# Turning the states of a graph network by VectorE and DRAM transfers in place of TensorE

## The diff under test

For 48 of the 50 tiles of the first two passes (all but each pass's last), `y` is no longer transposed by TensorE. ScalarE applies ReLU in place on `y`; VectorE transposes it within blocks of 32x32 into `y_flip`; SyncE stores `y_flip` to DRAM, waits for the store, and loads `h_t` by four transfers that put the blocks in their places in runs of 32 numbers. The products of these tiles stand at the twenty-first step of the next aggregation, in place of the thirteenth. `y` has one buffer in place of two.

```diff
+            def by_dma(i):
+                return TILES <= i < AGGS and i % TILES != TILES - 1
 # SyncE
+            def move_flips(i):
+                n = flips_to(i)
+                sp.wait_ge(s_h, n)
+                if n > 2:
+                    sp.wait_ge(s_fld[n % 2], flips_loaded(n - 2))
+                sp.dma_start(flips[n % 2, :, :], y_flip[:, :]).then_inc(s_fst, 16)
+                sp.wait_ge(s_fst, flips_stored(n))
+                sp.wait_ge(s_ps, i - 1)
+                blocks = flips[n % 2, :, :].rearrange("(g r) (c q e) -> q r c g e", g=4, c=KC, q=4)
+                for q in range(4):
+                    sp.dma_start(h_t[i % 2][32 * q:32 * q + 32, :, :].rearrange("r c (g e) -> r c g e", g=4), blocks[q]).then_inc(s_fld[n % 2], 16)
...
+                if k and by_dma(k + TILES - 1):
+                    move_flips(k + TILES - 1)
                 if not first_tile(k) and ps < 2:
                     store_state(k + TILES - 1)
 # TensorE
+                if a == 0 and by_dma(i):
+                    n = flips_to(i)
+                    pe.wait_ge(s_fld[n % 2], flips_loaded(n))
+                elif a == 0:
+                    pe.wait_ge(s_ht, i + 1)
...
-                        if a == 6:
+                        if a == 6 and not by_dma(i):
                             transpose_y(i)
-                        if a == 12:
+                        if a == (20 if by_dma(i) else 12):
                             product(i, 0)
                             product(i, 1)
 # ScalarE
+                if k and by_dma(i):
+                    act.wait_ge(s_y, k)
+                    act.activation(y[0:TN, :], y[0:TN, :], ACT.Relu).then_inc(s_ht, 1)
 # VectorE
+            def flip(i):
+                n = flips_to(i)
+                dve.wait_ge(s_ht, i + 1)
+                if n > 1:
+                    dve.wait_ge(s_fst, flips_stored(n - 1))
+                dve.transpose(y_flip[:, :], y[:, :]).then_inc(s_h, 1)
...
                 if k:
                     mean_plus_state(k - 1)
+                if k and by_dma(i):
+                    flip(i)
```

More of the change, by code:

```diff
@@ L104, in gnn_kernel @@
     states = nc.dram_tensor("states", [AGGS * P, D], F32).ap()
+    flips = nc.dram_tensor("flips", [2, P, D], F32).ap()
     degrees = nc.dram_tensor("degrees", [N], F32).ap()
@@ L136, in gnn_kernel @@
     deg_t = sb("deg_t", [P, TILES])
-    y = [sb(f"y{b}", [P, D]) for b in range(2)]
-    h_t = [sb(f"h_t{b}", [P, KC, TN]) for b in range(2)]
+    y = sb("y", [P, D])
+    y_flip = sb("y_flip", [P, D])
+    h_t = [sb(f"h_t{b}", [P, KC, P]) for b in range(2)]
     row_max = sb("row_max", [P, 1])
@@ L319, in gnn_kernel @@
     s_bias = sem("bias_loaded")
-    s_w0 = [sem(f"first_weights_loaded{k}") for k in range(KC)]
+    s_w0 = [sem(f"first_weights_or_flips_loaded{k}") for k in range(2)] + [sem("first_weights_loaded2"), sem("first_weights_loaded3_or_flips_stored")]
+    s_fld, s_fst = s_w0[0:2], s_w0[3]
     s_w = [sem(f"weights_loaded{b}") for b in range(LAYERS)]
@@ L344, in gnn_kernel @@
     s_tp = sem("transposed")
-    s_ht = sem("h_t_ready")
+    s_ht = sem("state_or_h_t_by_act")
     s_pn = sem("pn_ready")
@@ L358, in gnn_kernel @@
     s_y = sem("y_ready")
-    s_h = sem("normed")
+    s_h = sem("flipped_or_normed")
     s_dve = sem("dve_step")
@@ L478, in scales_done, with flips_to, flips_loaded, flips_stored @@
         return k + 2 * (-(-k // TILES)) + (part + 1 if first_tile(k) else 1)
+    def by_dma(i):
+        return TILES <= i < AGGS and i % TILES != TILES - 1
+    def flips_to(i):
+        return len([n for n in range(i + 1) if by_dma(n)])
+    def flips_loaded(n):
+        return 16 + 64 * ((n + 1) // 2)
+    def flips_stored(n):
+        return 16 + 16 * n
+    def turned_by_pe(i):
+        return i + 1 - flips_to(i)
+    FLIPS = flips_to(AGGS - 1)
     def builder_of(w):
@@ L947, in transpose_y @@
                 for k in range(KC):
-                    last = pe.transpose(p_t[:, k * P:k * P + TN], y[(i - TILES) % 2][0:TN, k * P:(k + 1) * P], ident[0:TN, 0:TN])
+                    last = pe.transpose(p_t[:, k * P:k * P + TN], y[0:TN, k * P:(k + 1) * P], ident[0:TN, 0:TN])
                 last.then_inc(s_tp, 1)
@@ L952, in transpose_keep @@
                 t = i - AGGS
-                pe.wait_ge(s_h, t + 1)
+                pe.wait_ge(s_h, FLIPS + t + 1)
                 pe.wait_ge(s_ht, i)
@@ L963, in product @@
                 l = i // TILES
+                if a == 0 and by_dma(i):
[3 more added lines that the diff above has]
+                    pe.wait_ge(s_ht, i + 1)
                 if a == 0:
-                    pe.wait_ge(s_ht, i + 1)
                     if i % TILES == 0 and l:
@@ L977, in product @@
                         pe.wait_ge(s_w0[k], 16)
-                    last = pe.matmul(to[0:TN, :], h_t[i % 2][:, k, :], weights[l % 2][:, a, k, :], start=k == 0, stop=k == KC - 1)
+                    last = pe.matmul(to[0:TN, :], h_t[i % 2][:, k, 0:TN], weights[l % 2][:, a, k, :], start=k == 0, stop=k == KC - 1)
                     if k == KC - 1:
@@ L992, in message_product @@
                 for k in range(4):
-                    last = pe.matmul(p_n[i % 2][0:TN, k * F:(k + 1) * F], h_t[i % 2][:, k, :], w_in_sb[:, min(k, 1), :], start=True, stop=True)
+                    last = pe.matmul(p_n[i % 2][0:TN, k * F:(k + 1) * F], h_t[i % 2][:, k, 0:TN], w_in_sb[:, min(k, 1), :], start=True, stop=True)
                 last.then_inc(s_pn, 1)
@@ L1252, in transposed @@
             def transposed(i, func):
-                act.wait_ge(s_tp, i + 1)
+                act.wait_ge(s_tp, turned_by_pe(i))
                 if 2 <= i < AGGS + 2:
@@ L1257, in transposed @@
                     act.wait_ge(s_pn, i - 1)
-                act.activation(h_t[i % 2][:, :, :], p_t[:, :].rearrange("p (k n) -> p k n", k=KC)[:, :, 0:TN], func).then_inc(s_ht, 1)
+                act.activation(h_t[i % 2][:, :, 0:TN], p_t[:, :].rearrange("p (k n) -> p k n", k=KC)[:, :, 0:TN], func).then_inc(s_ht, 1)
             def row_hi(i):
@@ L1333, in _ @@
                 tb = builder_of(TILES + k)
+                if k and by_dma(i):
+                    act.wait_ge(s_y, k)
+                    act.activation(y[0:TN, :], y[0:TN, :], ACT.Relu).then_inc(s_ht, 1)
                 if tb is not None:
                     for j in range(PARTS):
-                        if j == 2 and k:
+                        if j == 2 and k and not by_dma(i):
                             transposed(i, ACT.Relu)
                         evict_blocks(tb, j)
-                elif 0 < k and i < AGGS:
+                elif 0 < k and i < AGGS and not by_dma(i):
                     transposed(i, ACT.Relu)
@@ L1640, in mean_plus_state @@
                 dve.wait_ge(s_sti[k % 2], loads_of(k))
-                if 2 <= k < 2 * TILES:
-                    dve.wait_ge(s_tp, k - 1 + TILES)
-                dve.scalar_tensor_tensor(out=y[k % 2][0:TN, :], in0=p_agg[k % 2][0:TN, :], scalar=inv_deg[0:TN, k % TILES:k % TILES + 1],
+                i = k - 1 + TILES
+                if TILES <= i < AGGS and not by_dma(i):
+                    dve.wait_ge(s_tp, turned_by_pe(i))
+                dve.scalar_tensor_tensor(out=y[0:TN, :], in0=p_agg[k % 2][0:TN, :], scalar=inv_deg[0:TN, k % TILES:k % TILES + 1],
                                          in1=st_in[k % 2][0:TN, :], op0=ALU.mult, op1=ALU.add).then_inc(s_y, 1)
+            def flip(i):
[4 more added lines that the diff above has]
+                dve.transpose(y_flip[:, :], y[:, :]).then_inc(s_h, 1)
             def add_residual(k):
@@ L1652, in moments @@
                 dve.wait_ge(s_y, k + 1)
-                ch.link(dve.bn_stats(stats[0:TN, :], y[k % 2][0:TN, :]))
+                ch.link(dve.bn_stats(stats[0:TN, :], y[0:TN, :]))
                 ch.link(dve.bn_aggr(mv[0:TN, :], stats[0:TN, :]))
@@ L1659, in normed @@
                 dve.wait_ge(s_rstd, 2 * t + 2)
-                dve.tensor_scalar(keep[0:TN, t, :], y[k % 2][0:TN, :], mv[0:TN, 0:1], rstd[0:TN, 0:1], ALU.subtract, ALU.mult).then_inc(s_h, 1)
+                dve.tensor_scalar(keep[0:TN, t, :], y[0:TN, :], mv[0:TN, 0:1], rstd[0:TN, 0:1], ALU.subtract, ALU.mult).then_inc(s_h, 1)
             def far_planes(ps):
@@ L1791, in _ @@
                     mean_factors()
+            ch.link(dve.memset(y[:, :], 0.0))
             for k in range(AGGS):
```

## The computation

```python
for l in range(3):
    neigh = segment_sum(h[src], dst, num_segments=n) * inv_deg
    h = h @ Ws_self[l] + neigh @ Ws_neigh[l] + bs[l]
    if l != 2:
        h = relu(h)
x = layernorm(x + h)
# then the second network over x, with 53125 edges, and another layer norm
```

## Where the time went without the edit

| what | value |
|---|---|
| time, median of three runs | 2080.23 us (2068.89 to 2084.7) |
| profiled execution, its own time | 2084.09 us |
| its span | 2082.2 us |
| TensorE matmul busy | 1912.1 us, 92% |
| VectorE busy | 1267.9 us, 61% |
| ScalarE busy | 590.8 us, 28% |
| GpSimd busy | 1094.4 us, 53% |
| mean granted TensorE clock | 0.957 of full speed |
| 700 to 1000 us: TensorE busy, clock, DMA share | 291.53 of 300 us, 0.99, 0.32 |
| 256 KB loads of the node states | 75 |
| a 252 KB store to DRAM, issue to landing | 3.4 us |

### One profiled run, no edit

How to read it: one execution, slowest core, us unless ns; L and a number is a source line. 1 busy time by engine, 2 the same in 40 slices (tenths; PEclk the granted TensorE clock), 3 DMA queues, 4 the chain that set the end, 5 groups by cost and what they waited for, 6 DMA issues and landing times. The chain is left out here.

```text
span 2082.2 us, 23637 instructions
## 1 busy us (share of the span) xinstructions
PE 1912.1 (92%) x8451; PEld 1215.1 (58%) x8451; DVE 1267.9 (61%) x1837; ACT 590.8 (28%) x1380; POOL 1094.4 (53%) x1030
## 2 busy tenths in 40 slices
PE   7999999999999989999999989999966878878886
PEld 3455465555555545555555556666655766766675
DVE  6999988699633333333333345555336868777786
ACT  1466532000000000000000000110135757666664
POOL 4500000000587887888887607888764666665560
PEclk9999999999999999999999999999967989999998
DMA  4365553222333243332332155556432333332331
GB/s 147 106 196 183 194 171 120 101 83 88 98 100 95 76 130 85 100 95 89 95 89 83 60 177 174 185 191 200 138 101 66 83 89 97 95 82 78 93 88 28
DMA packets 127605, 236.72 MB, mean 114 GB/s; under 512 B 28533, under 2 KB 71135, under 8 KB 127484
## 3 DMA queue, kind: packets, MB, share of 16 engines
q1 hardware_dynamic: 93452, 179.50, 27.0%
q0 software_dynamic: 34032, 55.66, 9.9%
HBM read 159.94 MB, written 75.11 MB: 113 GB/s over the span
## 5 line engine op out<-in xcount | busy, mean ns | idle before, releaser
L1142 PE MATMUL low<-table,abuf 125*125 125x512 f16 x3750 | 848.6, 381 | 4.4 <-DVE abuf L1590 4.4
L1142 PEld LDWEIGHTS low<-table,abuf 125*125 125x125 bf16 x3750 | 507.4, 137 | 301.9 <-issue 31.8
L978 PE MATMUL mid<-wbuf,h_t 128*125 128x512 f32 x1200 | 558.1, 602 | 8.2 <-DVE st_out L1636 5.4
L841 POOL DMA_INDIRECT by_src<-scat_row,sort x416 | 482.9, 1161 | 126.1 <-issue 120.2
L846 POOL DMA_INDIRECT table<-msg_table,wbuf x294 | 310.8, 1057 | 198.9 <-DVE table L1888 105.6
L978 PEld LDWEIGHTS mid<-wbuf,h_t 128*125 128x125 f32 x1200 | 214.8, 189 | 219.8 <-issue 200.6
L1176 PE MATMUL low<-table,wbuf 128*125 128x256 f32 x900 | 247.8, 433 | 95.0 <-ACT table L1375 70.3
L1643 DVE SCALAR_TENSOR_TENSOR y<-low,inv_deg,st_in 125x512 f32<-125x512 f32 x75 | 56.2, 750 | 367.2 <-issue 161.9
L1176 PEld LDWEIGHTS low<-table,wbuf 128*125 128x125 f32 x900 | 189.6, 216 | 140.9 <-issue 70.3
L1590 DVE TENSOR_TENSOR abuf<-abuf,row_scale 125x3125 bf16<-125x3125 bf16 (+3 forms) x84 | 256.6, 3060 | 0.0
L833 POOL TENSOR_TENSOR scat_row<-scat_row 128x64 f32<-128x64 f32 x26 | 13.8, 530 | 459.8 <-DVE sort L1759 459.3
(11 more groups left out here) (217 smaller groups left out, 1658.2 us busy)
## 6 DMA issues: line engine op xcount, KB each, us to landing
abuf<-adj SPq DMA_DIRECT2D x75, 781.2 KB
adj<-table SPq DMA_DIRECT2D x25, 781.2 KB, 4.5
states<-st_out SPq DMA_DIRECT2D x75, 256.0 KB
st_in<-states SPq DMA_DIRECT2D x75, 256.0 KB
early_rows<-sort POOLq DMA_DIRECT2D x30, 320.0 KB
table<-early_rows SPq DMA_DIRECT2D x25, 384.0 KB
by_src<-scat_row,sort POOLq DMA_INDIRECT x416
by_src<-blank SPq DMA_DIRECT2D x25, 252.0 KB, 3.4
```

The costliest lines, as they stand in the source:

```text
L841: pool.indirect_dma_start(out=by_src, out_offset=bass.IndirectOffsetOnAxis(ap=place_i[:, k * PIECE + j:k * PIECE + j + 1], axis=0), in_=sc ...
L978: last = pe.matmul(to[0:TN, :], h_t[i % 2][:, k, :], weights[l % 2][:, a, k, :], start=k == 0, stop=k == KC - 1)
L1142: last = pe.matmul(p_agg[k % 2][0:TN, :], a_tile[k % 3][:, a, :], table[ps % 2][0:TN, a, h, :], start=a == 0 and h == 0, stop=a == TILES - ...
```

## A guess before measuring

TensorE was taken to set the pace. About 5 us of wait less 1.0 us saved a tile, about 4 us on 48 tiles, made it 190 us slower: 2270 us, range 2110 to 2390.

## On the chip

Run time went up by 11.8%.

The changed kernel takes 2324.41 us (median of ten runs, 2306.31 to 2336.2), beside 2075.03 us for the kernel before (ten runs too): a ratio of 1.1182, with a 95% interval of 1.1135 to 1.1228.

What follows compares the result with a forecast made beforehand.

Steps and rivals of the forecast that it cites:

- Direction: Whole kernel: slower by over 1%, chance 0.85; within 1% 0.06; faster by over 1% 0.09.
- a chain of some 15 us: From the sum to the product: y's write 0.75, ReLU and VectorE transpose 1.5, store 4.5, gathers 8.5 us.
- about 5 us of wait a tile: TensorE at the product's new place: 8.9 us of adjacency matmuls first, then about 5 us waiting for the state.
- the upper end of the range: Whole kernel: 2390 us, with slower gathers or a lower clock once TensorE idles.
- The gathers: Four loads of the state: 2048 packets at 50 ns, 6.4 us over 16 engines, plus a 2.6 us landing.
- The store behind the adjacency load: Store of transposed y to DRAM: 4 to 5 us, behind an adjacency load issued at the same moment as y.
- The saving: Four transposes for each of 48 tiles leave TensorE: about 1.0 us a tile, 48 us in all.
- The product later costs VectorE nothing: Product later in the tile: no cost to VectorE, as about 2 us of matmuls still follow it.
- The way to the other side: Transfers overlap, short packets take half the time, chain ends within 9 us: only the saving left, 2035 us.

## Review

### Why the prediction was right

- **Direction, and the main cause.** It was forecast that TensorE would stand at the product and wait for the state on its way through DRAM, where it had transposed the state itself. This is the main cause of the measured 2324.41 us: with all ReLUs, VectorE transposes and transfers in place, but products that read a constant tile and do not wait for the gathers (the four loads that bring the state back from DRAM), the kernel took 2067.34 us. The wait is worth 257 us. In the profile it is 186.8 us of idle in front of the products, and 68 us because they ran at a lower clock behind it (626.1 us busy, 557.9 without the waits).
- **The size, near in part by luck.** The forecast took a chain of some 15 us from y to the product, less 8.9 us of adjacency matmuls that TensorE has left, as about 5 us of wait a tile; less 1.0 us saved, 190 us on 48 tiles. Its own terms give 15.25 - 8.9, which is 6.3 and not 5, and so some 255 us in place of 190. Measured, the chain took 11.5 us on average and the wait 3.9 us a tile, 186.8 us in all. The wait is more than 11.5 - 8.9, as in some tiles y itself started up to 3.9 us after its sum was ready. The low clock behind the waits, 68 us, stood in the sum at nothing and was left to the upper end of the range. With 16 us saved and 9 us for the later product, the parts come to 187 + 68 - 16 + 9 = 248 us, beside 249 measured. The forecast of 2270 us lies 54 us low; too long a wait and too large a saving, with a slip in the sum and no clock, partly cancel.
- **The gathers, mis-sized.** They were taken as 50 ns for each packet of 128 bytes, and 8.5 us in all. They took 4.42 us (median) from the first issue to the product. With two of the four left out, the DMA engines' time on that queue fell by some 634 us for 50688 packets, 12.5 ns each. The step was then 1.37 us shorter, what two issues take (0.65 us each): at this size they cost by issue and landing, not by packets.
- **The store behind the adjacency load, right.** 4 to 5 us were forecast; the median is 4.14 us to the first gather. With store and gathers moved ahead of the adjacency load, the state load and two stores of zeros in SyncE's order it took 2.1 us, and the kernel 2117.29 us: 207 of the 257 us hang on what stands ahead of the store in that one queue. In the changed kernel the store took 5.76 us to the first gather where a 781 KB load was issued 2.2 us ahead of it, and 2.16 us where that load was 6.0 us ahead. By the Trainium skill, "DMA: Bandwidth & Descriptors", the section on queues, rings and completion order, each DMA engine takes the descriptors of a queue in the order of the ring; the trace agrees. No run put the load on another queue, so the order within the queue and the plain sharing of the 16 engines are not told apart.
- **The saving, mis-sized.** TensorE's transposes were taken as 1.0 us a tile, 48 us, from their busy time and the idle in front. Beside a kernel with the late product alone (2082.94 us) their removal gave 16 us. In tiles 16 to 49 a tile became 0.48 us shorter (600.3 to 584.5 us over 33 tiles). Up to tile 49 the profile without the wait is 27 us ahead; 10 us of it are lost in the third pass, where TensorE stands 10.27 us at one point until VectorE, and before it GpSimd, is done with the sorted edges. Where the other few microseconds go was not traced.
- **"The product later costs VectorE nothing", wrong in the first sixteen tiles.** With TensorE's transposes kept and only the product later the kernel took 2082.94 us beside 2074.04. Tiles 8 to 16 grew from 145.8 to 159.1 us, since VectorE's sorting stands between a product and the next y; TensorE's idle for y is 15.0 us there. In the changed kernel they took 192.2 us. In the plain tiles 16 to 49 the forecast held: they fell from 618.8 to 600.3 us. The first eight tiles grew from 154.2 to 165.5 us; 6.5 us of that is TensorE's idle for y, and what makes y late there was not traced.
- **The way to the other side, priced too low.** A chain that ends within 9 us was to leave only the saving, 2035 us. With store and gathers first in SyncE's order the chain took 9.0 us on average (median 8.75), and the kernel took 2117.29 us: 49.5 us of wait stayed, 27.9 of it in tiles 8 to 16, with 21 us of low clock (579.4 us of product against 558.1), and the saving was smaller than taken.

### What to carry to other kernels

When work leaves a full engine for a detour through DRAM, add up the whole chain against what the engine still has to do in the meantime: above that every microsecond is paid, with a part more for TensorE's clock. With the chain brought down to about what TensorE had left, the detour still cost 2% here, as some tiles stayed above it. Price the store by what is issued just ahead of it in the same queue; moving that behind the chain was worth 207 us here. Moving a product later also moves everything that stands behind it in the order of the engine that reads it. And time taken off one engine shows only until the next engine's work is due: here 10 us of it went to a wait for the sorted edges.

### What the runs showed of the hardware

- A wait of about 4 us costs TensorE more than its length: the granted clock was 0.57 in the 3.7 us behind one of 3.76 us, and a product that took 7.13 us in the kernel before (16 matmuls) took 8.83 us behind a wait of 4.21 us. Shorter waits cost too: with two of the four gathers left out, tiles 16 to 24 waited 18.7 us in all, none over 2.93 us, and their products took 7.93 us each, where they took 7.03 without the waits.
- Gathers from DRAM in runs of 128 bytes took about 12.5 ns a packet on the DMA engines (all packets that the change adds, the stores of 2 KB rows too, 17 ns), and 0.63 us each of SyncE's time (median) for 512 runs, where a plain load or store of 125 or 128 rows took 0.33 us.
- VectorE's transpose of 128x512 numbers of 32 bits in blocks of 32 took 0.71 us, as long as its other passes over that tile.
